# A sixteen-batch layer stack: second experts lag one batch, and thirteen pieces of the next attention join the score list on two shared banks

**Profile.** How to read it: one execution, slowest core, us unless ns; L and a number is a source line. 1 busy time by engine, 2 the same in 40 slices (tenths; PEclk the granted TensorE clock), 3 DMA queues, 4 the chain that set the end, 5 groups by cost and what they waited for, 6 DMA issues and landing times.

```text
span 7130.9 us, 119911 instructions
## 1 busy us (share of the span) xinstructions
PE 6192.1 (87%) x39920; PEld 4689.0 (66%) x39921; DVE 5332.4 (75%) x5594; ACT 4812.1 (67%) x9108; POOL 4396.0 (62%) x2633
## 2 busy tenths in 40 slices
PE   6999989989989989989989997696888888888887
PEld 4788788888788788788788886364344344344343
DVE  4898898898898898898888887123666566566566
ACT  5989899889889989989889996131333333423333
POOL 4999999999999999999999997121111111111111
PEclk9999999999999999999999998798899999989999
DMA  1111111121121111111111111412121121121221
GB/s 60 63 72 69 65 73 64 65 73 69 65 73 69 65 67 69 71 67 67 68 71 67 69 70 47 100 37 49 32 44 32 35 48 28 38 44 28 45 38 30
DMA packets 179802, 410.99 MB, mean 58 GB/s; under 512 B 18222, under 2 KB 138694, under 8 KB 146396
## 3 DMA queue, kind: packets, MB, share of 16 engines
q1 hardware_dynamic: 169372, 382.80, 18.0%
q0 software_dynamic: 9792, 20.10, 0.9%
HBM read 351.63 MB, written 51.21 MB: 56 GB/s over the span
## 4 chain that ended last, share of the span: by engine, by line
POOL 38%; issue 29%; PE 17%; DVE 8%; DMA 3%; ACT 2%; SPq 1%; DVEq 0%; POOLq 0%; ACTq 0%
POOL state L787 34%; PE psW L1998 4%; PE psW L1816 3%; POOL b_diag L791 2%; DMA ks<-parts_dram 2%; DVE neg_max L1442 2%; DVE state L1199 1%; PE psY L1826 1%; PE psY L1998 1%; PE psB L1896 1%; ACT decay L915 1%; DVE sl L1527 1%; PE psYT L1626 1%; POOL x_sorted L800 1%; PE psD L1616 1%
## 5 line engine op out<-in xcount | busy, mean ns | idle before, releaser
L787 POOL TENSOR_TENSOR state<-state,c_ring 128x1024 f32<-128x1024 f32 x1536 | 3663.9, 2407 | 298.7 <-DVE state L1199 291.8
L1199 DVE TENSOR_TENSOR_SCAN state<-decay,psD 128x1024 f32<-128x1024 f32 x1536 | 3420.0, 2271 | 379.7 <-PE psD L1617 301.1
L915 ACT ACTIVATE decay<-dt,a_neg 128x511 f32<-128x511 f32 x3072 | 2038.1, 713 | 336.2 <-DVE state L1199 330.0
L1616 PE MATMUL psD<-ident,dT 128*128 128x128 f32 x9216 | 1570.5, 280 | 282.1 <-DVE state L1199 270.9
L926 ACT ACTIVATE dT<-uT,bT 128x384 f32<-128x384 f32 x3072 | 1707.2, 605 | 2.4 <-PE psD L1617 2.2
L1626 PE MATMUL psYT<-ident,state 128*128 128x128 f32 x12288 | 1627.6, 277 | 53.6 <-POOL state L787 43.6
L1626 PEld LDWEIGHTS psYT<-ident,state 128*128 128x128 f32 x12288 | 1413.6, 143 | 83.8 <-POOL state L787 83.6
L1616 PEld LDWEIGHTS psD<-ident,dT 128*128 128x128 f32 x9216 | 1115.1, 144 | 511.6 <-DVE state L1199 363.1
L1617 PE MATMUL psD<-b_diag,uT 128*128 128x128 f32 x6144 | 1212.4, 280 | 0.0
L1617 PEld LDWEIGHTS psD<-b_diag,uT 128*128 128x128 f32 x6144 | 952.2, 196 | 0.0
L743 POOL TENSOR_TENSOR rstd<-vare,neg_half 128x4 f32<-128x4 f32 x33 | 33.4, 1012 | 812.1 <-DVE vare L1185 812.1
(11 more groups left out here) (281 smaller groups left out, 6675.5 us busy)
## 6 DMA issues: line engine op xcount, KB each, us to landing
c_ring<-c_dram SPq DMA_DIRECT2D x256, 1024.0 KB, 4.6
parts_dram<-parts SPq DMA_DIRECT2D x34, 576.0 KB, 3.7
qs<-parts_dram SPq DMA_DIRECT2D x102, 192.0 KB, 6.3
ks<-parts_dram SPq DMA_DIRECT2D x102, 192.0 KB, 6.7
xt_in<-x_sorted SPq DMA_DIRECT2D x72, 96.5 KB, 1.9
h_in<-h_dram SPq DMA_DIRECT2D x18, 384.0 KB, 3.4
y_in<-y_tok SPq DMA_DIRECT2D x18, 384.0 KB, 4.1
w_sb<-w SPq DMA_DIRECT2D x4, 1536.0 KB, 20.0
```

The source lines that it names most:

```text
L787: pool.tensor_tensor(state[v % STATES][:], state[v % STATES][:], by, ALU.mult).then_inc(weighed.sem, 1)
L915: last = act.activation(decay[v % DECAYS][:, j, 1:T], dt[par][:, m, 1:T], ACT.Exp, scale=a_neg[:, m, n:n + 1])
L1199: dve.tensor_tensor_scan(flat(state[v % STATES]), flat(decay[v % DECAYS]), flat(psD[v % 2]), 0.0, ALU.mult, ALU.add).then_inc(scanned.sem, 1)
L1616: pe.transpose(psD[v % 2][:, j, c * P:(c + 1) * P], dT[n % DRIVES][:, c, m * P:(m + 1) * P], ident[:])
```

**Starting point.**

| | us |
|---|---|
| median of 3 runs | 7138.78 (7137.55 to 7141.6) |
| the profiled execution, its own time | 7132.64 |
| its span | 7130.9 |
| PE busy in the span | 6192.1 (87%) |
| DVE busy | 5332.4 (75%) |
| ACT busy | 4812.1 (67%) |
| POOL busy | 4396.0 (62%) |

**Computes.**

```python
qkv = x @ W_qkv + b_qkv                      # of the layer-normed rows
scores = einsum('bhqd,bhkd->bhqk', q, k) / np.sqrt(D)
attn = jax.nn.softmax(scores, axis=-1)
out = einsum('bhqk,bhkd->bhqd', attn, v) ... @ W_out + b_out
h = h + out
...
weights, indices = _gate(x2, gate_weight, gate_bias)      # x2: layer norm of h
h1 = einsum('td,eid->tei', x2, w1);  h3 = einsum('td,eid->tei', x2, w3)
y = einsum('tei,edi,te->td', silu(h1) * h3, w2, cw)
z = silu(x2 @ sw1.T) * (x2 @ sw3.T) @ sw2.T
return h + y + z
```

**Patch.** Attention of batch b is now followed by the experts of batch b - 1, and beside them runs a list of 63 pieces: for batch b the four transposes of heads, two transposes of the heads' result, two halves of the attention output, two transposes of the normed rows and the logits; for batch b + 1 the two halves of values, 48 scores and two transposes of maxima. All are on psB and psC in turn. Each expert has six steps of TensorE (two halves of each weight product in, two halves out of the expert before), with one or two pieces behind each. The key projection moves into the attention (all four query and key products at i = 5 to 8), the copies of the transposed input from VectorE to ScalarE at i = 4, the splitting of keys and the choosing of experts (of batch b - 1) into the attention on VectorE. The input rows, the router's weights and the transposed rows get a second buffer; one memset is added. The first and last batches are written out: the first has no experts beside its pieces, the last has no scores beside it, no blank batch is prepared, and the experts of batch 15 stand alone at the end.

```diff
+def items_beside_experts(following):
+
+    items = [("heads", c) for c in range(TC)]
+    if following:
+        items += [("values", half) for half in range(2)]
+    items += [("heads_T", k) for k in range(KT)] + [("attended", half) for half in range(2)]
+    rows = [("rows_T", k) for k in range(KT)]
+    if following:
+        group = HPG * TC
+        scores = [("score", q) for q in range(HEADS * TC)]
+        items += scores[0:11] + rows + scores[11:15] + [("gate", 0)] + scores[15:group + 4] + [("maxima", 0)]
+        items += scores[group + 4:2 * group + 4] + [("maxima", 1)] + scores[2 * group + 4:]
+    else:
+        items += rows + [("gate", 0)]
     return items
 
 
-ITEMS = score_items()
-ITEM_TURNS = [0, 0, 7, 7, 7, 7, 7, 8, 7]
-assert sum(ITEM_TURNS) == len(ITEMS)
+def first_items():
+
+    group = HPG * TC
+    scores = [("score", q) for q in range(HEADS * TC)]
+    return scores[0:group + 4] + [("maxima", 0)] + scores[group + 4:2 * group + 4] + [("maxima", 1)] + scores[2 * group + 4:]
+
+
+ITEMS = {True: items_beside_experts(True), False: items_beside_experts(False)}
+FIRST_ITEMS = first_items()
+ITEM_TURNS = {True: [5, 5, 8, 8, 8, 8, 7, 7, 7], False: [4, 4, 0, 0, 3, 0, 0, 0, 0]}
+PIECES = {0: [0, 0, 0, 0, 0, 0], 3: [1, 1, 1, 0, 0, 0], 4: [1, 1, 1, 1, 0, 0], 5: [1, 1, 1, 1, 1, 0],
+          7: [1, 1, 1, 1, 1, 2], 8: [1, 1, 1, 2, 1, 2]}
+NORMALISE_AFTER = {True: ("score", 3), False: ("attended", 1)}
...
+        def in_turn(eng, stage):
+
+            stage(0, 0, True, True)
+            with eng.Fori(1, NB - 2, 2) as b:
                 for half in range(2):
-                    stage(Turn(b, half), half)
+                    stage(Turn(b, half), 1 - half, False, True)
+            stage(NB - 1, 1, False, False)
...
-        K_BANKS = (psY[0:KP, 2, :], psC[0:KP, :])
-        V_BANKS = (psB[:], psW[:, 2, :])
+        K_BANKS = (psY[0:KP, 1, :], psY[0:KP, 2, :])
...
+                    if i == 4 and following:
+                        for k in range(KT):
+                            copy_half(n3, b + 1, 0, k, xqT, FRONT_BANKS[k])
                 for e in range(E + 1):
-                    act.wait_ge(fp1.sem, fp1.at(b, e + 1))
-                    if e >= 3:
-                        act.wait_ge(fsilu.sem, fsilu.at(b, e - 2))
-                    act.activation(th[:, e % 3, :], psW[:, e % 2, :], ACT.Tanh, scale=0.5).then_inc(ftanh.sem, 1)
-                    copy_items(b + 1, items_of(e))
-                    if e >= 1:
-                        take_expert(b, e - 1)
-                take_expert(b, E)
-
+                    pieces = pieces_of(e, following)
+                    if not first:
+                        tanh_expert(b + -1, e)
+                    for piece in pieces[0:4]:
+                        for j in piece:
+                            take_item(b, par, ITEMS[following], j)
+                    if e >= 1 and not first:
+                        take_expert(b + -1, 1 - par, e - 1)
+                    for piece in pieces[4:]:
+                        for j in piece:
+                            take_item(b, par, ITEMS[following], j)
+                if not first:
+                    take_expert(b + -1, 1 - par, E)
...
-                enter(b + 1, 1 - par)
+                if following:
+                    enter(b + 1, 1 - par)
+                if not first:
+                    choose_experts(b + -1, cw[1 - par])
+                dve.wait_ge(h_free3.sem, h_free3.at(b, 1))
+                dve.tensor_tensor(h_acc[par][:], h_in[par][:], bo_sb[:].unsqueeze(1).to_broadcast([P, TC, D]), ALU.add).then_inc(based.sem, 1)
                 copy_group(0)
-                split(b + 1, 0)
+                if following:
+                    split(b + 1, 0)
                 copy_group(1)
+                if following:
+                    split(b + 1, 1)
                 copy_group(2)
-                o_bank = (psY[:, 0], psY[:, 1], psY[:, 2], psC[:])
-                for c in range(TC):
-                    o = o_bank[c][:, 0:HG * P].rearrange("p (h d) -> p h d", d=32)
-                    dve.wait_ge(og_tr.sem, og_tr.at(b, c + 1))
-                    dve.reciprocal(r_sum[:, c, :], o[:, :, HD]).then_inc(a_norm.sem, 1)
-                    dve.wait_ge(a_norm.sem, a_norm.at(b, 2 * c + 1))
-                    dve.tensor_tensor(xn[:, c, :].rearrange("p (h d) -> p h d", d=HD), o[:, :, 0:HD],
-                                      r_sum[:, c, :].unsqueeze(2).to_broadcast([P, HEADS, HD]),
-                                      ALU.mult).then_inc(a_norm.sem, 1)
-                values(b + 1, 0)
-                copy_second_half(b, 0)
-                values(b + 1, 1)
-                h = h_acc[par]
-                for c2 in range(2):
-                    dve.wait_ge(ao.sem, ao.at(b, c2 + 1))
-                    dve.tensor_tensor(h[:, 2 * c2:2 * c2 + 2, :], h[:, 2 * c2:2 * c2 + 2, :],
-                                      psY[:, c2, 0:2 * D].rearrange("p (c d) -> p c d", c=2), ALU.add).then_inc(resid3.sem, 1)
-                    dve.wait_ge(resid3.sem, resid3.at(b, c2 + 1))
-                    for c in (2 * c2, 2 * c2 + 1):
-                        dve.bn_stats(stats[:, c, :], h[:, c, :]).then_inc(n4.step.sem, 1)
-                aggregates(n4, b, 0)
-                normalise(n4, b, 0, xn, h)
-                copy_second_half(b, 1)
-                split(b + 1, 1)
-                choose_experts(b)
                 for e in range(E + 1):
...
+                    pieces = pieces_of(e, following)
+                    for piece in pieces[0:4]:
+                        for j in piece:
+                            take_item(b, par, ITEMS[following], j, following)
+                    if not first:
+                        silu_expert(b + -1, e)
+                    for j in pieces[4]:
+                        take_item(b, par, ITEMS[following], j, following)
+                    if not first:
+                        gate_expert(b + -1, e)
+                    for j in pieces[5]:
+                        take_item(b, par, ITEMS[following], j, following)
...
+            def item(b, par, items, j):
 
                 if j >= 2:
-                    kind, i = ITEMS[j - 2]
-                    if kind == "s":
-                        pe.wait_ge(mx.sem, mx.at(b, maximum_of(i)))
-                    else:
-                        pe.wait_ge(nm_c.sem, nm_c.at(b, i + 1))
-                kind, i = ITEMS[j]
-                if kind == "s":
+                    wait_taken(b, *items[j - 2])
+                kind, i = items[j]
+                bank = ITEM_BANKS[j % 2]
+                if kind == "heads":
+                    if i == 0:
+                        pe.wait_ge(og_c.sem, og_c.at(b, HG))
+                    for g in range(HG):
+                        mm = pe.transpose(bank[:, g * P:(g + 1) * P], og[:, g, i * P:(i + 1) * P], ident[:])
+                    mm.then_inc(og_tr.sem, 1)
+                elif kind == "values":
+                    project_values(i, bank)
+                elif kind == "heads_T":
+                    if i == 0:
+                        pe.wait_ge(a_norm.sem, a_norm.at(b, 2 * TC))
+                    transpose_rows(xn, i, bank).then_inc(heads_tr.sem, 1)
+                elif kind == "attended":
+                    if i == 0:
+                        pe.wait_ge(heads_T.sem, heads_T.at(b, KT))
+                    for c in (2 * i, 2 * i + 1):
+                        for k in range(KT):
+                            mm = pe.matmul(bank[:, (c % 2) * D:(c % 2 + 1) * D], xnT[:, k, c * P:(c + 1) * P],
+                                           wo_sb[:, k, :], start=(k == 0), stop=(k == KT - 1))
+                    mm.then_inc(ao.sem, 1)
+                elif kind == "score":
+                    if i == 0:
+                        laid_out(b + 1)
                     hd, c = divmod(i, TC)
-                    pe.matmul(ITEM_BANKS[j % 2][:], qs[par][0:96, hd, c * P:(c + 1) * P], ks[par][0:96, hd, :],
+                    pe.matmul(bank[:], qs[1 - par][0:96, hd, c * P:(c + 1) * P], ks[1 - par][0:96, hd, :],
                               start=True, stop=True).then_inc(s1.sem, 1)
-                else:
-                    transpose_maxima(b, i, ITEM_BANKS[j % 2])
+                elif kind == "maxima":
+                    transpose_maxima(b + 1, i, bank)
+                elif kind == "rows_T":
+                    if i == 0:
+                        pe.wait_ge(n4.xn.sem, n4.xn.at(b, TC))
+                    transpose_rows(xn, i, bank).then_inc(n4.tr.sem, 1)
+                elif kind == "gate":
+                    pe.wait_ge(n4.T.sem, n4.T.at(b, KT))
+                    for c in range(TC):
+                        for k in range(KT):
...
+            def expert_step(b, par, e, step):
+
+                if step < 4:
+                    which, k = divmod(step, KT)
+                    if step == 0 and e >= 2:
+                        pe.wait_ge(fhid.sem, fhid.at(b, e - 1))
```

(148 more changed lines are left out.)

267 lines of the change are left out of this document (154 added, 113 removed).

**After the run.** Change in run time: -3.7%.

The kernel with the change takes 6870.8 us (median of four runs, 6868.85 to 6881.67) against 7138.43 us before; the ratio is 0.9627, 95% interval 0.9611 to 0.9644. That is faster by 267.6 us, where 198.8 us were forecast; the time lies inside the range by 0.8 us, at its lower edge. The profiled execution has a span of 6868.6 us against 7130.9 us.

What follows compares the result with a forecast made beforehand. TensorE, with waits for the engine emptying its banks, was taken to bound each step. Ends of 95 and 155 us and 14 steps of 120 us gave 1930 against 2120 us; saving 190, leaned to 200: 6940 us, range 6870 to 7030.

Steps and rivals of the forecast that it cites:

- The middle's waits would leave the path: Between attention and experts: the middle's chain leaves the path, its waits hidden behind expert products that need nothing from it.
- I lean slightly further: Whole kernel: saving raised from 190 to 200 us, since the middle's lowered clock returns too.
- 72 + 8 = 80 us: Fused stage: 72 us for nine experts beside scores, plus about 8 us of the middle's work that should show.
- old pace of 8.05 us an expert: Expert stage before the change: one expert beside scores takes 8.05 us, silu to silu, so nine would take 72 us.
- 8 of the middle's 12 us would show: Between expert steps: 12 us of middle work moves there; about 8 us shows, as experts 0 and 1 have slack.
- the 120 us forecast: An inner step after the change: 80 us fused stage and 40 us attention.
- 16 x 132.5 = 2120 us: Loop before the change: 16 steps of 132.5 us each, the base from which the saving was taken.
- The choosing of experts and the wait for the keys' layout would go from the path: Start of expert stage, some 7 us with choosing and a 3.9 us wait; layout starts an attention tail earlier, ending its wait.
- The attention was forecast at 40 us: Attention in each step: 36 + 4 = 40 us, as the 3.8 us key projection moves into it.
- 95 + 155 = 250 us: Loop's ends: first step without experts about 95 us, last step with the experts alone behind it about 155 us.
- The way to the other side: Fused stage: added pieces stall the experts' chain through bank emptying and fixed order; step 136 us, about 7173 us; slower: 0.03.

**Why the prediction was right, and where its sizes were off.**

The prediction said faster, by overlap of the middle (the short dependent products between attention and experts) with experts of the batch before. That is the main cause: with the thirteen pieces of the middle put back before the first expert, and all else of the change kept, the kernel took 7092.0 us against 6870.8 us, 221 us more (an inner step of 129.9 against 114.3 us). The second cause is the finer placement of the pieces between the expert products, 94 us. The two numbers hold for taking one thing out at a time and add up to more than the 267.6 us; with the pieces in clumps, as before the change, the overlap is worth 150 us (7114.8 against 6965.2 us). The mechanism was right; that the time still fell inside the range, by 0.8 us, was luck, as the saving was 69 us larger than forecast.

1. The middle's waits would leave the path. Right, but only part of the overlap's worth. Between those two kernels the same 7069 records of TensorE left it idle for 94.6 us more and took 122.5 us more while busy, at a mean clock of 0.90 against 0.96. In the kernel with the middle first, the wait of 4.4 us for the norm is followed by 12 us at half clock: with five useless products filling just that wait, the kernel took 7046.0 in place of 7092.0 us, though it did more work. The forecast gave the clock 10 us in all ("I lean slightly further"); the clock behind this one wait alone is worth 46 us when the middle stands alone. Not all of the 94.6 and 122.5 us are the middle's: the kernel with the middle first also has the stall of point 3.

2. The fused stage (nine experts with all pieces between them) was put at 72 + 8 = 80 us, and took 73.6 us. This is the mis-sized term. The 72 us carried the old pace of 8.05 us an expert into a kernel that places its pieces differently: with one piece behind each half product an expert with seven scores takes 6.8 to 7.1 us. That 8 of the middle's 12 us would show was not measured by itself. With the old clumps put back the kernel took 6965.2 us and a step 121.1 us, nearly the 120 us forecast; so the placement, which the prediction did not price, is worth 94 us, and that is more than the 69 us by which the forecast missed. The base was off the other way: the loop before was put at 16 x 132.5 = 2120 us and took 2107.1, as the one step that was read is 1.4 us longer than the average of 131.1.

3. The two causes are not additive. The same fine placement in the kernel before made it 13 us slower (7151.6 us), and with the middle first it was worth 23 us (7114.8 without it, 7092.0 with it). In both, the faster experts are in the trace (four in 27.5 us in place of 31 or more), and so is one of 13 us, at a clock of 0.66 to 0.74, which takes 9 us with the clumps. In every step of these two kernels a small subtraction on VectorE falls inside a GpSimd addition there and takes 1.70 us in place of 0.17, and TensorE stops for 2.6 to 2.9 us; in the kernel after and in those with clumps neither happens. No run took this stall out by itself, so its share is argued. In the kernel before, an edited order at the keys' wait also cost 1.3 us a step, so that run does not price the placement alone.

4. The choosing of experts and the wait for the keys' layout would go from the path: they did (the 4.1 us wait is gone from TensorE's waits), but with the middle first and the clumps back, where both are still gone, a step takes 131.2 us, as much as the 131.1 us before. The traces show where it went. From the last head group to the first expert's silu that kernel takes 26.0 us and the kernel before 26.6, though the choosing no longer stands there: its middle is 3.7 us longer, on two shared banks, and ends at half clock. From the first silu to the last it takes 60.4 us in place of 63.3, with the wait for the keys gone, and the attention takes 3.3 us more. No run took one of these out alone.

5. The attention was forecast at 40 us and took 39.6. The key projection costs there what the query's does, 1.8 us of idle ScalarE for each of its two products.

6. The ends were forecast at 95 + 155 = 250 us and took 97.8 + 142.2 = 240.0 us. The experts alone at the end take 4.7 us each. The ends, with the blank batch left out, were worth 32 of the 268 us.

7. The way to the other side, pieces stalling the experts' own chain to a step of 136 us, did not come about in the kernel after: all TensorE waits for VectorE beside the experts are 5.6 us in a step, the longest 1.4 us.

**What to carry to other kernels.**

When a stretch of short dependent steps is to be overlapped with independent products, count twice: its waits, and the work behind the long ones, which runs at half clock. Between the kernels with and without overlap TensorE was idle for 94.6 us more, and busy for 122.5 us more with the same work; 46 us of that were shown to hang on one wait. Ask of a changed order how finely the pieces alternate, not only which lie side by side, since the pace read from the old placement need not hold. And test a placement inside the kernel that will use it: the same one was worth 94 us, 23 us or -13 us according to what stood around it. When a placement gains less than its pace promises, look for one short instruction that became long: here a subtraction of 0.17 us that took 1.70 us in every step.

**What the runs showed of the hardware that was not expected.**

- Five extra products, 4.46 us together, in each of 15 steps made a kernel 46 us faster, by keeping the granted clock at 1.00 (2.4 GHz) through a wait of 4.4 us.
- In a well-filled stretch a single stop of TensorE of 2.6 us was followed by some 7 us at 0.50 in one kernel and 10 us in another, in which a pair of expert records took 1.9 to 2.1 us in place of 1.02. Ahead of the stop a 128x16 subtraction on VectorE took 1.70 us in place of 0.17 beside a GpSimd addition of 1.80 us.
- A higher busy share need not mean less time: in the traces the kernel before with fine placement has 47 us less of idle TensorE than without it, and its stage of the loop is as long (2108.0 and 2107.1 us), at a mean clock of 0.90 in place of 0.93.
